# Moving the DMA transposes behind the row-sum trip, and turning group 1 on TensorE

## The diff under test

Group 1 is turned by TensorE, by two units T in head 0, and its Q unit waits for their copies instead of for a DMA. In odd heads the DMA transposes of the next group are issued behind the trip of the row sums 2h instead of ahead of it.

```diff
@@ units_of(h)
         if h == 0:
-            u += [("V", 0, 2), ("V", 0, 3)]
+            u += [("V", 0, 2), ("V", 0, 3), ("T", 1, 0), ("T", 1, 1)]
@@ sync(q)
-        turn_tiles(q, 1)
         for h in range(NT):
             if h > 0:
                 recip_trip(q, 2 * h - 1)
             if h >= 2:
                 residual_trip(q, h - 2)
+            recip_trip(q, 2 * h)
             if h % 2 == 1 and h // 2 + 2 <= LAST:
                 turn_tiles(q, h // 2 + 2)
-            recip_trip(q, 2 * h)
@@ unit(q, u), kinds Q and K
             if j == 0:
+                if g < 2:
+                    q.wait_ge(sem["unit_free"], UNIT[("T", g, 1)] + 1)
+                else:
+                    q.wait_ge(sem["hT_in"], 32 * (g - 1))
                 if g == 0:
-                    q.wait_ge(sem["unit_free"], UNIT[("T", g, 1)] + 1)
                     q.wait_ge(sem["w_in%d" % w], 16)
-                else:
-                    q.wait_ge(sem["hT_in"], 32 * g)
```

## The computation

```python
# per batch entry: x [2048, 1024], 16 "heads" of attention, 8 experts
h = layernorm(x) * (1 + ca) + sa
Q, K, V = h @ wq + bq, h @ wk + bk, h @ wv + bv
# Q.reshape(B * H, S, D) without a transpose: one head is 128 consecutive tokens,
# its 2048 rows of 64 are the 16 column blocks of these tokens
attn = softmax(Q @ K.T / 8)
a = (attn @ V).reshape(B, S, E) @ wo + bo + h
x = x + ga * (layernorm(a) * gamma + beta)
h = layernorm(x) * (1 + cb) + sb
gate = softmax(h @ gate_w + gate_b)      # kept where >= 0.1, renormalized
x = x + gb * sum_e gate[:, e] * (h @ expert_w[e] + expert_b[e])
```

## The kernel as it stood

| what | us |
| --- | --- |
| time, median of 3 (lowest, highest) | 1280.82 (1279.15, 1283.14) |
| profiled execution: its own time | 1280.04 |
| its span on the slowest core (all cores) | 1278.5 (1266.4 to 1278.5) |
| PE busy | 1126.3 (88%) |
| DVE busy | 676.8 (53%) |
| ACT busy | 516.5 (40%) |
| chain that ended last | PE 71%, DVE 11%, DMA 8% |
| group 0 turned by TensorE: 8 transposes of a tile, and the copy to hT | 1.01, and 0.69 |
| DMA transposes hT<-hb: issue of one, median; issue to landing, median and longest | 1.23; 2.8 and 13.8 |

### Profiler output for the unedited kernel

One profiled execution on the slowest core, in us unless ns is written; L12 is line 12 of the kernel. 1 busy time (PEld: TensorE's weight loads), 2 busy tenths in 40 slices (PEclk: granted clock), 3 DMA queues, 4 the chain that ended last, 5 costly groups with the idle time before them and its releaser, 6 DMA issues.

```text
span 1278.5 us, 16302 instructions; the slowest of 8 cores (1266.4 to 1278.5 us)
## 1 busy us (share of the span) xinstructions
PE 1126.3 (88%) x5884; PEld 494.1 (39%) x5884; DVE 676.8 (53%) x796; ACT 516.5 (40%) x597; POOL 95.5 (7%) x134
## 2 busy tenths in 40 slices
PE   0365787998989989989989899999999999999997
PEld 0143332443434424434434333344433444444443
DVE  4551785474465555645754455564356333333388
ACT  1012664785777767868767788300000000000000
POOL 1100120000000001000000121210110110000000
PEclk9997997998999989999989999999999999999999
DMA  8996662122222132121203665361330303101023
GB/s 255 193 205 90 205 193 72 59 67 75 75 67 84 51 107 67 40 77 59 59 17 74 108 117 86 83 162 61 66 66 1 66 12 56 66 1 66 1 115 148
DMA packets 81105, 111.01 MB, mean 87 GB/s; under 512 B 50017, under 2 KB 50017, under 8 KB 81026
## 3 DMA queue, kind: packets, MB, share of 16 engines
q1 hardware_dynamic: 57714, 67.92, 17.9%
q0 software_dynamic: 20192, 42.03, 16.9%
q10 hardware_dynamic: 3120, 0.01, 0.1%
HBM read 110.29 MB, written 16.91 MB: 99 GB/s over the span
## 4 chain that ended last, share of the span: by engine, by line
PE 71%; DVE 11%; DMA 8%; DVEq 5%; issue 3%; SPq 1%; ACT 1%; ACTq 0%; POOLq 0%
PE P L626 29%; PE P L579 16%; PE P L495 7%; PE P L567 7%; DMA mod<-wmod 4%; PE P L527 4%; PE P L506 4%; DVEq L793 2%; DVE facc L977 2%; DVE raw L767 1%; SPq L335 1%; DVE xr L794 1%; DVE mod L682 1%; ACT PT L444 1%; DVEq L784 1%
## 5 line engine op out<-in xcount | busy, mean ns | idle before, releaser
L444 ACT ACTIVATE PT<-P 128x1024 bf16<-128x1024 f32 x512 | 498.5, 1023 | 204.0 <-PE P L569 166.6
L579 PE MATMUL P<-PT,Vt 128*65 128x512 bf16 x1024 | 277.1, 394 | 41.4 <-DVE raw L767 41.0
L977 DVE SCALAR_TENSOR_TENSOR facc<-P,wgate,facc 128x1024 bf16<-128x1024 f32 x112 | 143.8, 1284 | 200.7 <-PE P L626 199.3
L579 PEld LDWEIGHTS P<-PT,Vt 128*65 128x65 bf16 x1024 | 95.0, 112 | 210.3 <-issue 158.9
L626 PE MATMUL P<-wv_sb,h2T 128*128 128x512 bf16 x512 | 115.1, 383 | 0.0
L626 PE MATMUL P<-wk_sb,h2T 128*128 128x512 bf16 x512 | 111.2, 379 | 0.0
L626 PE MATMUL P<-wo_sb,h2T 128*128 128x512 bf16 x512 | 110.8, 379 | 0.0
L626 PE MATMUL P<-wq_sb,h2T 128*128 128x512 bf16 x464 | 101.1, 379 | 0.0
L567 PE MATMUL P<-Qn,Kt 64*128 64x512 bf16 x256 | 79.7, 382 | 6.9 <-ACT PT L444 5.3
L495 PE MATMUL P<-hT,wq_sb 128*128 128x256 bf16 x512 | 68.0, 282 | 18.3 <-DMA hT<-hb 13.5
L567 PE MATMUL P<-Qx,Kt 64*128 64x512 bf16 x256 | 81.7, 390 | 1.1 <-ACT PT L444 1.1
(11 more groups left out here) (125 smaller groups left out, 923.7 us busy)
## 6 DMA issues: line engine op xcount, KB each, us to landing
mod<-wmod POOLq DMA_DIRECT2D x32, 512.0 KB, 4.7
xin<-x SPq DMA_DIRECT2D x16, 512.0 KB, 5.3
mod<-wmod SPq DMA_DIRECT2D x16, 512.0 KB, 10.5
xr<-x SPq DMA_DIRECT2D x16, 512.0 KB, 3.8
rbc<-recips SPq DMA_DIRECT2D x32, 256.0 KB, 3.7
xnew<-xr SPq DMA_DIRECT2D x16, 512.0 KB, 4.3
wq_sb<-ew POOLq DMA_DIRECT2D x16, 256.0 KB, 5.9
wk_sb<-ew POOLq DMA_DIRECT2D x16, 256.0 KB, 5.8
```

Of the source, the lines that this page charges most:

```text
L444: q.activation(PT[n % 4][:, :], S[n % 3][:, :], AF.Exp, bias=-3.0, scale=0.125).then_inc(sem["exp_done"])
L579: mm = q.matmul(PV[0:65, :], v4[:, h % 4, 2 * p + i, :], cols(PT[n % 4], i, 512), start=(p == 0 and i == 0), stop=(p == 7 and i == 1))
L977: q.scalar_tensor_tensor(acc, ps[:, :], w, acc, ALU.mult, ALU.add).then_inc(sem["job_free"])
```

## Measured

The kernel now needs 4.6% less time.

The changed kernel takes 1225.4 us (median of four runs; 1223.6 to 1227.8) beside 1282.0 us (median of four; 1279.2 to 1293.2): 56.6 us less, ratio 0.954 with a 95% interval of 0.949 to 0.960. Runs in which the cores of a whole die had a lower clock are left out of all figures in this document.

The account below looks back on a forecast made before the run. TensorE was taken to set the pace in the attention stage. Gains of 13 + 32 + 10 = 55 us, less 6 us for possible losses, gave 1232 us from 1281, range 1221 to 1249.

Parts of the forecast that it names:

- both mechanisms: Attention stage: TensorE's group 1 transpose wait goes, and so do odd heads' waits behind sums SyncE holds back; 55 us together.
- sum of 55 us: Whole change: 13 us for group 1, 32 us for heads 3, 5, 7, 9, about 10 us for heads 1 and 11.
- The deduction of 6 us: Taken off the 55 us: wmod rows may pace VectorE in heads 0 and 1; step 24's copy may come somewhat late.
- A wait of TensorE counts in full here: Attention stage: TensorE has no gap between its waits, so a wait there goes straight into the time.
- 8 us a head: Heads 3, 5, 7, 9: 5.47 us wait plus about 2.7 us of work doubled at clock 0.50; 32 us for four.
- Heads 1 and 11, 10 us: Heads 1 and 11: the wait shows at another consumer, 4.8 us for CBb in head 1; about 10 us gained together.
- Group 1, 13 us: Q of group 1: 13.5 us wait and slow clock gone, about 2 us of TensorE transposes added; 13 us off.
- Two ways in which part of the gain would be given back: Wmod rows pacing VectorE in heads 0 and 1; step 24's copy somewhat late behind the layer norm; 6 us together.
- The way to the other side: Transposes land too late for next head's Q: six waits of 13.5 us, 81 us, kernel 1313 us; slower given 0.02.

## Looking back

### Why the prediction was right, and where its terms were off

The forecast was 1232 us, between 1221 and 1249; measured were 1225.4. The direction and both mechanisms held. The sum of 55 us before a deduction came close to the 56.6 measured, in part by luck: group 1 gave 3.7 us more than forecast, the odd heads together 3.4 us less, and 1.5 us came in heads 13 to 15, for which there was no term. The deduction of 6 us from this sum did not hold.

**The main cause.** SyncE issues its transfers in order. In six odd heads (1 to 11) it held a 4 KB transfer of row sums back until the V projection of the group was finished and two DMA transposes were issued. VectorE, also in order, stood 6.1 to 6.3 us at the reciprocal of these sums in heads 3, 5, 7 and 9. Its next copy of a chunk of attn @ V came late, and TensorE stood 5.2 to 5.5 us in each of these heads. Issuing the sums' trip ahead of the transposes, with nothing else changed, took the kernel from 1282.2 to 1243.1 us, 39 us; moving only the sums' own transfer ahead gave 33 of these 39. Turning group 1 on TensorE, with nothing else changed, gave 15 us (1267.0 us).

**A wait of TensorE counts in full here.** Right, and more than in full. TensorE stood 5.2 to 5.5 us per head and heads 3, 5, 7 and 9 got 8.1, 7.3, 7.8 and 6.9 us shorter. The rest is the granted clock behind the wait, 0.50 (1.2 GHz) for nearly 6 us in head 3 before and 1.00 (2.4 GHz) in the changed kernel's stretch without a wait. The forecast had 8 us a head, 32 us for four; measured were 30.1. The 8 us were read from head 3 alone, and not every head lost as much to the clock. Over the 6 us from about the end of the wait its mean was 0.50 in head 3 and 0.52 in head 7, but 0.72 in heads 5 and 9. Head 5 before (busy us of PE, PEld, DVE, ACT, POOL, then PEclk, DMA, GB/s):

```profile
384.00:390.00 6.00, 5.43 (x20) 2.12 (x21) 1.03 (x2) 2.71 (x3) 0.00 (x0) 0.72 0.57 157
```

The Trainium skill, in "TensorE: Matmul & The Clock Gate", section "Why this matters for your kernels", asks for no idle gaps between bursts of matmuls because the clock drops; the trace agrees with it: the granted clock fell to 0.50 at the gap in each of the four heads.

**Heads 1 and 11, 10 us.** Measured 5.3 + 3.2 = 8.5 us. TensorE's wait there was another: for VectorE to empty the PSUM bank of the units that compute rows of the modulation (4.8 us for CBb in head 1, 5.2 us in head 11), and not for a chunk copy. The cause, VectorE held at the reciprocal (4.4 and 3.6 us), was the one forecast. In head 11 a wait of 3.0 us stayed in the changed kernel.

**Group 1, 13 us.** This term was too small: from the first scores to the end of head 0 the kernel became 16.7 us shorter. The forecast took the 13.5 us wait, added something for the clock and let the transposes cost 2 us, read from group 0. They cost 1.2 us (two times 0.61, where group 0's had taken 1.01 each). Behind the old wait, at a granted clock of 0.50, the first 16 Q matmuls had taken 3.57 us instead of 1.91. The 16 Q matmuls right behind group 0's transposes took 3.57 us too, so that stretch seems to have run slow as well, though the profile reads a clock of 1.00 there. And the T units fill two blocks that Q units had filled; these Q matmuls moved into a later part of head 0, where TensorE had room (busy 44.9 of 52.1 us in head 0 before, 48.2 of 52.6 after): head 0 grew by only 0.5 us.

**The deduction of 6 us.** This step failed. Two ways in which part of the gain would be given back were named, and neither came. VectorE, no longer held in the gap, did not run into the transfers of wmod: with group 1 alone changed, heads 0 and 1 together are 0.6 us shorter than before, and VectorE's waits for these transfers are 8.4 us in all where they were 12.0. And the chunk copy at step 24 is on time behind the layer norm: heads 3, 5, 7 and 9 take 39.8 us, like heads 4, 8 and 12 (39.9). It was caution without a row behind it.

**The way to the other side.** Behind the trip of the row sums the transposes could have come late for the next head's Q; the forecast priced this at 13.5 us in each of six groups, 1313 us in all. They didn't come late, because the trip's last transfer is issued at about the time when V is done: in head 5 the transposes go out 1 us after V where it had been 0.1 us. Q, 11 us after V, found them landed; the longest took 7.0 us. Held back by four more blocks they did stop TensorE, by 3.0 to 4.4 us in five heads and 23 us in the time. The danger was of the right kind and the price given for it far too high: 13.5 us was the wait of group 1, and nearly half of that came from plain loads queued ahead (with 1 MB of them moved behind, the wait fell from 10.0 to 15.1 us on the eight cores to 3.0 to 9.7).

The Trainium skill, in "DMA: Bandwidth & Descriptors", section "Issuing engines are not separate DMA queues", states that DMAs of the scalar, sync and gpsimd engines run on the same 16 DMA engines and interleave there. The trace agrees: in the 15 us around this wait the packets of SyncE's queue add up to 78.7% and those of GpSimd's queue to 37.1% of the 16 engines' time, so both were at work there side by side. A price read in a crowded stretch isn't one for a quiet stretch.

### What to carry to other kernels

On an engine that issues transfers in order, sort the calls by when their results are wanted, not by size: a small transfer behind a long wait can stop the engine that bounds the kernel through a chain of in-order engines. Follow such a chain back from the wait of the bottleneck (here matmul, chunk copy, reciprocal, 4 KB transfer, transposes, V). Where the bottleneck has no slack between its waits, count the wait in full with the slow clock behind it, and look at each place for how long that clock lasts. Take off a loss elsewhere only where a row shows it.

### What the runs showed of the hardware

- A wait of TensorE of 5.2 to 5.5 us cost 6.9 to 8.1 us of time in this stage (heads 3, 5, 7, 9); one of 3.0 to 4.1 us, in the same heads with the transposes held back by four blocks, cost 4.5 to 5.9 us. The granted clock was 0.50 right behind the first kind and 0.72 on average over the 6 us that hold the end of one of the second kind:

```profile
368.00:374.00 6.00, 5.39 (x28) 2.45 (x28) 0.27 (x1) 2.17 (x3) 0.00 (x0) 0.72 0.59 175
```

- A DMA transpose of a 128 x 1024 bf16 tile landed 2.8 us after its issue where it went out ahead of the row sums' trip, 4.8 us right behind their broadcast, and 13.8 us behind a backlog of plain loads (median, median, longest). On TensorE the same tile took 0.61 us of matmuls at a granted clock of 1.00, and a copy of 0.69 us on VectorE.
